# Preparing one query tile's cross attention from fp32 queries, with rebuilt helpers and a new order of work

**Profile.** How to read it: one execution, slowest core, us unless ns; L and a number is a source line. 1 busy time by engine, 2 the same in 40 slices (tenths; PEclk the granted TensorE clock), 3 DMA queues, 4 the chain that set the end, 5 groups by cost and what they waited for, 6 DMA issues and landing times.

```text
span 175.4 us, 3457 instructions; the slowest of 8 cores (167.9 to 175.4 us)
## 1 busy us (share of the span) xinstructions
PE 160.6 (92%) x1188; PEld 100.8 (57%) x1188; DVE 121.5 (69%) x323; ACT 112.7 (64%) x268; POOL 64.6 (37%) x122
## 2 busy tenths in 40 slices
PE   7988997794997799997999999999999999999993
PEld 2476864563674376655556544776446575354772
DVE  4556998959799879995964896787953250858320
ACT  2268799774858588795753877748795775734420
POOL 8102879867599898722303110260001000000000
PEclk9999699999699659999755999999999999999999
DMA  4799973301487333214100624100002000000000
GB/s 56 234 300 273 326 254 97 77 0 47 118 172 125 70 93 105 72 39 150 40 13 4 175 71 154 39 7 30 33 4 71 21 30 6 2 0 0 0 30 30
DMA packets 9980, 14.77 MB, mean 84 GB/s; under 512 B 1787, under 2 KB 8331, under 8 KB 9291
## 3 DMA queue, kind: packets, MB, share of 16 engines
q1 hardware_dynamic: 9963, 14.55, 30.6%
HBM read 11.49 MB, written 2.88 MB: 82 GB/s over the span
## 4 chain that ended last, share of the span: by engine, by line
PE 68%; DMA 10%; POOL 7%; ACT 5%; issue 4%; SPq 2%; DVE 2%; POOLq 0%; ACTq 0%
PE T L616 10%; PE O L630 9%; PE L L706 8%; PE S L590 8%; PE L L686 6%; DMA x_tiles<-in_x 5%; PE L L676 5%; DMA qs<-q_parts 3%; PE L L575 2%; PE S L676 2%; PE T L686 2%; PE T L507 2%; PE L L696 2%; DMA qs<-mT 2%; PE L L507 1%
## 5 line engine op out<-in xcount | busy, mean ns | idle before, releaser
L1424 DVE TENSOR_REDUCE mx<-S 128x2 f32<-128x512 f32 x64 | 41.8, 684 | 9.0 <-PE S L590 8.5
L917 ACT ACTIVATE pr<-T 128x512 f32<-128x512 f32 x64 | 35.9, 593 | 13.6 <-PE T L616 13.0
L590 PE MATMUL S<-ks,qs 72*128 72x256 bf16 x128 | 25.4, 294 | 2.3 <-DMA qs<-q_parts 1.4
L616 PE MATMUL T<-qs,ks 75*128 75x256 bf16 x128 | 25.0, 298 | 1.1 <-DMA qs<-mT 1.1
L630 PE MATMUL O<-pr,vaug 128*32 128x256 f32 x256 | 18.2, 415 | 0.1
L616 PEld LDWEIGHTS T<-qs,ks 75*128 75x128 bf16 x128 | 11.4, 103 | 11.3 <-ACT pr L917 4.1
L590 PEld LDWEIGHTS S<-ks,qs 72*128 72x128 bf16 x128 | 11.0, 103 | 11.3 <-DVE mx L1424 3.2
L706 PE MATMUL L<-w,e 128*128 128x256 f32 x64 | 15.2, 383 | 0.2 <-ACT e L977 0.2
L706 PEld LDWEIGHTS L<-w,e 128*128 128x128 f32 x64 | 11.8, 190 | 2.9 <-issue 1.0
L479 PE MATMUL S<-y_out 128*128 128x512 bf16 x32 | 11.9, 498 | 1.3 <-POOL y_out L1056 1.3
L686 PE MATMUL L<-w,xnT 128*128 128x512 f32 x24 | 11.5, 601 | 0.4 <-ACT s_sb L961 0.4
(11 more groups left out here) (217 smaller groups left out, 324.9 us busy)
## 6 DMA issues: line engine op xcount, KB each, us to landing
w<-in_w SPq DMA_DIRECT2D x3, 1024.0 KB, 14.2
ks<-k_parts SPq DMA_DIRECT2D x12, 192.0 KB
qs<-q_parts SPq DMA_DIRECT2D x8, 288.0 KB
k_parts<-c_part SPq DMA_DIRECT2D x12, 64.0 KB, 3.4
q_parts<-q_part SPq DMA_DIRECT2D x12, 64.0 KB, 2.0
o_scratch<-o_sb SPq DMA_DIRECT2D x6, 128.0 KB, 1.7
num_den<-o_scratch SPq DMA_DIRECT2D x12, 64.0 KB
x_tiles<-in_x SPq DMA_DIRECT2D x4, 128.0 KB, 7.7
```

The costliest lines, as they stand in the source:

```text
L590: last = nc.tensor.matmul(s_bank[h % 2][:, qc * D:(qc + 1) * D], qs[0:MAX_ROW, b % RING, HEADS[h], qc * P:(qc + 1) * P], ks[0:MAX_ROW, b % ...
L616: last = nc.tensor.matmul(t_bank[h % 2][:, lc * D:(lc + 1) * D], ks[0:LAST_ROW, b % RING, HEADS[h], lc * P:(lc + 1) * P], qs[0:LAST_ROW, b ...
L917: nc.scalar.activation(pr[:, h // 4, h % 4, :, :].rearrange("p l q -> p (l q)"), t_bank[h % 2][:], ACT.Exp, scale=SCALE_X).then_inc(exp_do ...
L1424: nc.vector.tensor_reduce(mx[:, b, 2 * HEADS[h]:2 * HEADS[h] + 2], s_bank[h % 2][:].rearrange("p (c l) -> p c l", c=2), AX_X, ALU.max).the ...
```

**Old kernel.**

| | before |
|---|---|
| time, median of 3 runs (lowest, highest) | 178.27 us (176.66, 184.17) |
| profiled execution: its time, its span | 177.32 us, 175.4 us (core 5) |
| spans of the 8 cores | 174.0, 169.4, 168.9, 173.6, 167.9, 175.4, 168.3, 171.2 us |
| mean granted TensorE clock of the same cores | 0.941, 0.960, 0.970, 0.951, 0.970, 0.932, 0.970, 0.960 |
| busy PE / DVE / ACT / POOL | 92% / 69% / 64% / 37% |
| row maxima on DVE (L1424) | 64 reductions, 684 ns each, 41.8 us |
| shares of the chain of waits | PE 68%, DMA 10%, POOL 7%, ACT 5% |

**Reference program.**

```python
x = x + attn(layernorm(x))            # 16 heads of 16; softmax over adjusted scores
x = x + xattn(layernorm(x), ctx)      # 8 heads, read across the feature axis
x = x + ffn(layernorm(x))             # top 2 of 8 experts, silu(x@w1) * (x@w2) @ w3
...
# attn: scores s of one row are changed before the second softmax by
#   -0.01*sig*|k|  + sig*entropy*0.1/log(S)  + order[key]
#   +0.1*sig*(mean(s) - s)  - 0.1*sig*mean|s[1:]-s[:-1]|
# xattn, per sequence: q and ctx are read as (8 heads, 8 rows, 256 columns)
qk = einsum('bhdq,bhdl->bhql', qh, kh) / sqrt(8)
ret = einsum('bhql,bhdl->bhdq', softmax(qk), vh)
```

**Patch.** For tile 0 (`DIRECT`) the untransposed scores are fp32 products of 32 rows of the query tile itself with a copy of the context in which the rows of all other heads are zero; that copy (`cm`, 0.5 MB, masked on the host) is a new load. The transposed scores still use the 72-row operand. The bf16 parts of tile 0's queries are now made on ACT and POOL, as for the other tiles. The residual is added by DVE out of PSUM, where a product with the identity did it before. The scale and the epsilon of the layer norm's root move into ScalarE's logarithm. The value projection writes two halves of its output partitions from permuted weights, and its evacuation takes two instructions for four. The row terms are parted into an early part on POOL and a late part on DVE. The experts' weights are multiplied into the gate by POOL for all tiles but the last. Two small loads go to ACT's queue, and every entry of `START` is new.

```diff
-SHARED_QUERIES = (1, 2, 3)
+SHARED_QUERIES = (0, 1, 2, 3)
+
+DIRECT = (0,)
...
-    "row_terms": [12, 18, 31, 47],
-    "query_rest": [None, 30, 42, 50],
-    "query_lo": [None, 32, 44, 51],
-    "load_ones": [2],
-    "store_k": [0, 1, 7, 14],
-    "load_k": [3, 8, 9, 26],
-    "store_q": [4, 11, 18, 28],
...
+        cm = nd[:].rearrange("p k i c -> p (k i) c")
...
+            sp.dma_start(cm, t["cm"]).then_inc(cm_in, 16)
...
+                        for par in range(2):
+                            last = nc.tensor.matmul(b2[64 * par:64 * par + 64, b * P:(b + 1) * P], hT[:, kc, 64 * b:64 * b + 64],
+                                                    wvo[:, 0, kc, par * P:(par + 1) * P], start=kc == 0, stop=kc == KC - 1)
...
+                        col = 34 * (4 * (n % 2) + n // 2)
+                        last = nc.tensor.matmul(A_BANKS[u][2][64 * b:64 * b + 64, col:col + 34],
                                                 pT[:, n, 64 * b:64 * b + 64], vblk[:, u % 2, b, n, :, :],
...
-                                            start=kc == 0, stop=False)
-
-            def add_x(u):
-                pe.wait_ge(xb_ready, u + 1)
-                nc.tensor.matmul(A_BANKS[u][2][:, 0:D], ident[:], x[:, u, :], start=False, stop=True).then_inc(y_done, 1)
+                                            start=kc == 0, stop=kc == KC - 1)
+                last.then_inc(y_done, 1)
 
...
             def cross_scores(b, h):
                 v = HX * b + h
-                if h == 0:
+                direct = b // 2 in DIRECT
+                if direct and h == 0:
+                    pe.wait_ge(q_ready, b // 2 + 1)
+                    pe.wait_ge(cm_in, 16)
+                elif h == 0:
                     pe.wait_ge(q_loaded[b], 16)
                     pe.wait_ge(k_loaded[b // 2], 16 * PARTS)
                 if v >= 2:
                     pe.wait_ge(max_done, v - 1)
                 for qc in range(2):
+                    if direct:
+                        rg = 64 * (b % 2) + 32 * (HEADS[h] // 4)
+                        last = nc.tensor.matmul(s_bank[h % 2][:, qc * D:(qc + 1) * D], q_tile(b // 2)[rg:rg + 32, qc * P:(qc + 1) * P],
+                                                cm[rg:rg + 32, HEADS[h] % 4, :], start=True, stop=True)
+                        continue
                     last = nc.tensor.matmul(s_bank[h % 2][:, qc * D:(qc + 1) * D], qs[0:MAX_ROW, b % RING, HEADS[h], qc * P:(qc + 1) * P],
                                             ks[0:MAX_ROW, b % RING, HEADS[h], :], start=True, stop=True)
                 last.then_inc(s2_ready, 1)
@@ -607,6 +627,9 @@
                 v = HX * b + h
...
+                    if b // 2 in DIRECT:
+                        pe.wait_ge(q_loaded[b], 16)
+                        pe.wait_ge(k_loaded[b // 2], 16 * PARTS)
...
+            act.dma_start(ident[:], t["ident"]).then_inc(ident_in, 16)
+            act.dma_start(smalls[:], t["smalls"]).then_inc(small_in, 16)
...
-            def residual1(u):
-                act.wait_ge(var2_ready, u + 1)
-                nc.scalar.activation(x1[:, u, :], A_BANKS[u][2][:, 0:D], ACT.Copy).then_inc(x1_ready, 1)
...
-                for i in range(2):
-                    ins = nc.scalar.activation(hT[:, :, :, i, :],
-                                               A_BANKS[u][0][:, 0:D].rearrange("p (c b t) -> p c b t", c=2, b=2), ACT.Copy)
-                ins.then_inc(hT_ready, 1)
+                nc.scalar.activation(hT[:].rearrange("p c t -> p (c t)"), A_BANKS[u][0][:, 0:D], ACT.Copy).then_inc(hT_ready, 1)
...
-            def row_terms(u):
+            def early_terms(u):
 
                 R = rows[:, u]
                 if u >= 1:
-                    pool.wait_ge(w_arg, u)
-                pool.wait_ge(rz_ready, u + 1)
-                pool.wait_ge(sed_done, u + 1)
+                    pool.wait_ge(early_ready, u)
+                pool.wait_ge(max_ready, 2 * u + 2)
                 pool.wait_ge(abs_done, u + 1)
                 pool.wait_ge(sum_done, u + 1)
                 pool.wait_ge(logs_ready, u + 1)
-                link(tt(R[:, ENT, :], R[:, RZ, :], R[:, SED, :], ALU.mult))
-                link(tt(R[:, ENT, :], R[:, LNZ, :], R[:, ENT, :], ALU.subtract))
                 link(tt(R[:, T0:T0 + 5, :], R[:, 0:5, :], cf[:], ALU.mult))
                 link(tt(R[:, T0:T2, :], R[:, T0:T2, :], R[:, T2:T4, :], ALU.add))
-                link(tt(R[:, T0, :], R[:, T0, :], R[:, T1, :], ALU.add))
-                link(tt(R[:, T1, :], R[:, T4, :], R[:, T0, :], ALU.add))
+                tt(R[:, T0, :], R[:, T0, :], R[:, T1, :], ALU.add).then_inc(early_ready, 1)
+
+            def late_terms(u):
+
+                R = rows[:, u]
+                pool.wait_ge(rz_ready, u + 1)
+                pool.wait_ge(sed_done, u + 1)
+                link(tt(R[:, SED, :], R[:, RZ, :], R[:, SED, :], ALU.mult))
+                link(tt(R[:, SED, :], R[:, SED, :], cf[:, 3, :], ALU.mult))
+                pool.wait_ge(early_ready, u + 1)
+                link(tt(R[:, T0, :], R[:, T0, :], R[:, SED, :], ALU.subtract))
+                link(tt(R[:, T1, :], R[:, T0, :], R[:, T4, :], ALU.add))
                 link(tt(R[:, T0, :], R[:, T0, :], R[:, T1, :], ALU.subtract))
                 tt(R[:, T4, :], R[:, T0, :], R[:, T4, :], ALU.add).then_inc(w_arg, 1)
 
             def query_rest(u):
                 pool.wait_ge(q_ready, u + 1)
...
+            def weigh(k, i):
+
+                pool.wait_ge(wt_ready, k + 1)
+                pool.wait_ge(sg_ready, 2 * k + i + 1)
+                half = sg[:, i * HALF:(i + 1) * HALF].rearrange("p (e f) -> p e f", e=4)
+                tt(half, half, wt[:, k % 2, 4 * i:4 * i + 4].unsqueeze(2).to_broadcast([P, 4, P]), ALU.mult).then_inc(sgw_ready, 1)
...
-            def layernorm_stats(v, st8, src, done):
+            def layernorm_stats(st8, src, done):
                 link(nc.vector.bn_stats(st8[:, 0:6], src))
-                link(nc.vector.bn_aggr(st8[:, 6:8], st8[:, 0:6]))
-                nc.vector.tensor_scalar(v[:, 0:1], st8[:, 7:8], EPS, None, ALU.add).then_inc(done, 1)
-
-            def newton(v, ready, var_ready, u, done=None):
-
+                nc.vector.bn_aggr(st8[:, 6:8], st8[:, 0:6]).then_inc(done, 1)
+
+            def newton(v, var, ready, var_ready, u, done=None):
+
+                dve.wait_ge(var_ready, u + 1)
+                link(nc.vector.tensor_scalar(v[:, 0:1], var, EPS, -4.0, ALU.add, ALU.mult))
                 dve.wait_ge(ready, u + 1)
-                dve.wait_ge(var_ready, u + 1)
                 link(nc.vector.scalar_tensor_tensor(out=v[:, 3:4], in0=v[:, 2:3], scalar=v[:, 2:3], in1=v[:, 0:1],
                                                     op0=ALU.mult, op1=ALU.mult))
-                link(nc.vector.tensor_scalar(v[:, 3:4], v[:, 3:4], -0.5, 1.5, ALU.mult, ALU.add))
-                ins = nc.vector.tensor_tensor(v[:, 3:4], v[:, 3:4], v[:, 2:3], ALU.mult)
+                ins = nc.vector.scalar_tensor_tensor(out=v[:, 3:4], in0=v[:, 3:4], scalar=3.0, in1=v[:, 2:3],
...
+            def residual1(u):
+                dve.wait_ge(y_done, u + 1)
+                dve.wait_ge(xb_ready, u + 1)
+                nc.vector.tensor_tensor(x1[:, u, :], A_BANKS[u][2][:, 0:D], x[:, u, :], ALU.add).then_inc(x1_ready, 1)
...
                 vb = (T0b, T1b)[i] if k == LAST else (L0, L1)[i]
-                dve.wait_ge(sg_ready, 2 * k + i + 1)
                 dve.wait_ge(vx_done, 2 * k + i + 1)
                 if k >= 1:
                     dve.wait_ge(hhT_done, 2 * (k - 1) + i + 1)
+                if k != LAST:
+                    dve.wait_ge(sgw_ready, 2 * k + i + 1)
+                    nc.vector.tensor_tensor(hh[:, i * HALF:(i + 1) * HALF], sg[:, i * HALF:(i + 1) * HALF], vb[:], ALU.mult).then_inc(hh_ready, 1)
+                    return
...
+        by_row = ctx.reshape(-1, P, D)
+        masked = np.zeros((P, 4, D), np.float32)
+        for j in range(4):
+            own = (lane // 8) % 4 == j
+            masked[own, j] = by_row[DIRECT[0]][own]
         feeds.append({
```

More of the change, by code:

```diff
@@ L20 @@
 BQ, BK, BV, GATES, GAMMA, EXPERT = 11, 13, 15, 17, 22, 23
-SMALLS = 31
+EPS4 = 31
+SMALLS = 32
 class Link:
@@ L53 @@
     "centre_x2": (0,),
+    "late_terms": (),
 }
-SHARED_QUERIES = (1, 2, 3)
+SHARED_QUERIES = (0, 1, 2, 3)
+DIRECT = (0,)
 START = {
[L61 to L80, removed]
+    "fills": [1],
+    "stats_x": [2, 5, 9, 10],
+    "normalise_x": [4, 7, 11, 13],
+    "setup": [6],
+    "spread_bv": [3],
+    "add_value_bias": [8],
+    "read_norms": [22, 31, 43, 83],
+    "row_max0": [12, 20, 36, 66],
+    "subtract_max0": [15, 10, 18, 38],
+    "row_max1": [13, 21, 37, 67],
+    "differences": [14, 26, 22, 34],
+    "subtract_max1": [16, 11, 19, 39],
+    "row_abs": [17, 28, 48, 69],
+    "row_sum": [18, 24, 53, 62],
+    "row_z": [19, 29, 52, 82],
+    "row_sed": [23, 33, 54, 86],
+    "attended": [27, 38, 60, 92],
+    "stats_x1": [32, 51, 68, 102],
+    "queries": [34, 28, 40, 104],
```

(191 more changed lines are left out.)

136 lines of the change are left out of this document (39 added, 97 removed), and 32 rows, old and new, of the table START.

**Forecast.** From about 60 us TensorE bounds the kernel: the end is when it is fed steadily plus the work left. Gains of 4, 1.5 and 2 less 1 give 6.5 us off 178.3 us: 172.0 us, range 165.5 to 179.0 us.

**After the run.** New time over old: 1.067, so slower.

The changed kernel takes 189.9 us (median of 10 runs, 187.8 to 200.5) against 177.7 us before (10 runs, 176.2 to 184.2). The ratio of the undisturbed runs is 1.067, with a 95% interval from 1.058 to 1.075: slower by 6.7%, or 12 us.

What follows compares the result with a forecast made beforehand.

Steps and rivals of the forecast that it cites:

- The clock on the new products: Tile 0's fp32 scores on TensorE: a head goes from 0.22 to about 0.86 us, priced from 0.43 us fp32 products.
- the extra 10 us: Tile 0's 16 heads of fp32 scores cost 10 us more of TensorE, in a stretch where it has slack.
- 1 to 2 us more through a shorter stretch at half clock: TensorE around 55 to 65 us: less time at granted clock 0.50 brings 1 to 2 us; 1.5 in the sum.
- the hole before 60 us: TensorE starved from 55 to 60 us, busy 3.3 of 5 us, until the first maxima's transfer lands at 60 us.
- The earlier start of the maxima: Tile 0's first scores start some 7 us earlier, first transposed product 4 to 5 us earlier; about 4 us reach the end.
- TensorE's smaller work: Tiles after 60 us: residual product (0.43 us a tile) goes, value projection (1.73 us) may halve; about 2 us gained.
- The whole sum: Whole kernel: 4 + 1.5 + 2 - 1 is 6.5 us, taken from 178.3 us; predicted 172.0 us.
- The dearer fp32 product as such: Tile 0's dearer scores that reach behind 52 us: a loss of up to 1 us.
- The strongest way to the other side: New order and fp32 scores delay tiles 2 and 3; a later gap drops the clock: about 182 us; slower by over 2%: 0.16.

**Why the prediction was wrong.**

**The main cause.** The change makes 32 score products of one tile in fp32 over 32 of TensorE's 128 rows, and while most of them run the granted clock is 0.50. In the changed kernel TensorE counted as busy in all of 45 to 65 us, at a clock of 0.50 (0.50 to 0.59 on seven cores, 0.72 on one), and the kernel took 189.9 us. With the same products taken over 128 rows (each then sums four heads) and nothing else changed, the clock there was 1.00 on all eight cores and the kernel took 171.1 us. So these rows are worth about 18 us, and the rest of the change gained some 6.6 us over before (177.7 us): together the 12 us by which the change is slower.

**The clock on the new products, the step that failed.** The prediction priced a head at about 0.86 us, from fp32 products of 128 rows at full clock, and let the extra 10 us fall into slack. At full clock the price was right: with 128 rows an instruction's median is 379 ns, the same as that of the residual product it was taken from, and the shortest of the 32-row instructions took 374 ns. In the changed kernel their median was 629 ns and a head took 1.64 to 2.00 us on the chain. A price read at the upper level of the clock was used for work that brings the lower level with it. And it is not only this work that pays: the projections and transposes between 45 and 68 us run at half clock too, such as the query and key projection of tile 3, 3.71 us for 16 instructions in the changed kernel and 2.05 us with 128 rows.

**"1 to 2 us more through a shorter stretch at half clock".** This had the wrong sign. The reasoning was that the clock falls when TensorE is idle, and that filling the hole before 60 us would keep it up. The hole was filled, and the time at half clock on the slowest core, by its mean clock, went from 23.9 to 44.5 us. Some 10 us of the 44.5 lie between 23 and 35 us, ahead of the first new product, and not on every core; but between 42 and 90 us each core was at half clock for 24 to 34 us, and with 128 rows none of them was. The slowest core there had 3.4 us at half clock in all (169.2 us at a mean of 0.990). Half of the 41 us between 44.5 and 3.4 is 20.6 us, an estimate of what the clock took if TensorE alone set the pace; the two spans, 187.0 and 169.2 us, are 17.8 us apart. The Trainium skill, "TensorE: Matmul & The Clock Gate", Part 1, says that the gate goes by how busy the engine has been; by that rule a full TensorE would have kept its clock. This trace doesn't bear that out, with 20.00 us busy of 20 at a clock of 0.50, and the measurement decides.

**The earlier start of the maxima.** Right in its direction, and in its size where the clock holds. The first untransposed scores were to start some 7 us before 47.6 us; they came at 42.1 us in the changed kernel and at 40.3 us with 128 rows. The first transposed product was forecast 4 to 5 us earlier than 60.0 us; with 128 rows it came at 55.8 us, and in the changed kernel at 69.4 us.

**TensorE's smaller work.** The value projection went from 1.73 us to 1.02 us a tile on the chain, which is 0.7 us for the halving that was thought possible, and the residual's product is gone. The whole sum, 178.3 - 6.5 or about 172 us, is near the time of the 128-row kernel, 171.1 us, but in part by luck: the slowest core's time at half clock there fell by 20.5 us (23.9 to 3.4), which is worth up to 10 us, where the sum had 1.5 us for it. The terms were not measured one by one.

**The dearer fp32 product as such.** It was put at up to 1 us behind the slack. In the old order, with the products over 128 rows, the kernel took 3.6% more than before, about 6 us, though its clock was the better one: by the mean clocks a core was at half clock for 15 us before and for 6 us here, so the products may have cost up to 10 us there (an estimate). The old order has no slack for them: the first transposed product came at 66.9 us. The new order with 128 rows is about 9 us faster than that (171.1 against some 180 us). How much of these 9 us is the order and how much the rebuilt helpers wasn't measured apart. The new order with the bf16 scores put back left TensorE idle for 11.2 us before the first score and took 184.6 us in the one undisturbed run, so order and early scores belong together.

**The strongest way to the other side.** It named the fp32 scores and a clock that drops, but through a gap in the work, and gave 182 us. No gap was needed.

**What stays open.** From 32 to 128 rows not only the rows grow but also the values that the array moves. In all these products three of four context rows are zero. The runs show that the clock goes up with the rows; whether the chip goes by rows or by another measure of the array's work is not told apart. The 32-row products also ran at full clock for some microseconds (42 to 44 us, 69 to 74 us), and the self attention has products of 32 rows too (L546), which the 128-row kernel runs at 1.00; what mix of work brings the clock down was not found.

**What to carry to other kernels.**

Before a matmul is moved to fewer rows of the array, look at the granted clock of a stretch where such matmuls are most of the work, and price it, and all that runs beside it, at that clock: here one tile's 32-row products cost about 18 us by the clock alone. A busy TensorE says nothing on its speed, so read the clock row beside the busy row, and count instructions per stretch (52 against 164 in the same 20 us). Two ways are left to try, and neither was run: a wider mask, which gives one head's scores over all 128 rows with more rows of zeros than the three in four of the 128-row kernel here, and several products packed into the array on purpose. Compare cores, since a marginal case (64 rows, 179.6 us) kept a clock of 1.00 on three cores and lost it on five.

The Trainium skill, "TensorE: Matmul & The Clock Gate", Part 3, says that with a contraction under 128 most of the array sits idle, and that the remedy is to run several matmuls at once in different tiles of it. In this kernel the change's own value projection does that by columns, 16 instructions in 1.02 us. By rows the scores did it once on each core, where two heads in different groups of 32 rows followed each other at full clock: eight instructions took 1.14 us in the timeline of the changed kernel, core 0, and a run of eight took 1.99 us in that of the 128-row kernel.

```profile
71.30 1.14 PE L607 MATMUL S<-num_den,q_first 32*128 32x256 f32 x8
```

**What the runs showed of the hardware.**

- The granted clock fell to 0.50 under a TensorE that counted as busy without a gap: 1.00 from 42 to 44 us, 0.62 from 44 to 46 us, then 0.50 up to 68 us, with 20.00 us busy of the 20 from 45 to 65. It fell a second time between 74 and 76 us (0.80, then 0.50), after four of the 32-row instructions at 73.8 us and just ahead of the next eight (3.71 us on the chain from 76.0 us).
- The same stretch of 20 us by rows: 32 rows 0.50 to 0.59 on seven cores and 0.72 on one, 64 rows 1.00 on three cores and 0.53 to 0.72 on five in one execution, 128 rows 1.00 on all eight.
- At half clock an instruction of such a product takes 629 ns in the middle, at full clock 374 ns with 32 rows and 379 ns with 128; in a row of eight at half clock the chain shows 3.71 us, and at full clock with 128 rows the timeline shows 1.99 us.
